# Quantised attention: five staggered chains of tiles, attention steps twenty tiles apart, and the zero point as one float32r product of stacked parts

### What does this kernel compute?

```python
def _layernorm(x, axis=-1, eps=1e-05):
    m = jnp.mean(x, axis=axis, keepdims=True)
    v = jnp.var(x, axis=axis, keepdims=True)
    return (x - m) / jnp.sqrt(v + eps)
...
        B, S, H = (1, 1024, 2048)
        NH, NKV, HD = (32, 8, 128)
        GS = 128
        WBITS = 4
        ZERO = float(2 ** (WBITS - 1))

        def _dequant_matmul(x, qw, scales):
            w = (qw.astype(jnp.float32) - ZERO) * jnp.repeat(scales, GS, axis=0)
            return x @ w
...
        b, s, _ = hidden_states.shape
        q = _dequant_matmul(hidden_states, qw_q, scales_q).reshape(b, s, NH, HD).transpose(0, 2, 1, 3)
        k = _dequant_matmul(hidden_states, qw_k, scales_k).reshape(b, s, NKV, HD).transpose(0, 2, 1, 3)
        v = _dequant_matmul(hidden_states, qw_v, scales_v).reshape(b, s, NKV, HD).transpose(0, 2, 1, 3)
        cos, sin = _rope_tables(s, hidden_states.dtype)
        q = _apply_rope(q, cos, sin)
        k = _apply_rope(k, cos, sin)
        rep = NH // NKV
        k = jnp.repeat(k, rep, axis=1)
        v = jnp.repeat(v, rep, axis=1)
        scores = jnp.einsum('bhqd,bhkd->bhqk', q, k) / math.sqrt(HD)
        causal = jnp.tril(jnp.ones((s, s), dtype=bool))
        scores = jnp.where(causal[None, None], scores, jnp.finfo(scores.dtype).min)
        attn = jax.nn.softmax(scores.astype(jnp.float32), axis=-1).astype(q.dtype)
        ctx = jnp.einsum('bhqk,bhkd->bhqd', attn, v)
        ctx = ctx.transpose(0, 2, 1, 3).reshape(b, s, NH * HD)
        return _dequant_matmul(ctx, qw_o, scales_o)
...
    x = x + _L0_xattn_ref(_layernorm(x, axis=-1), pos_BxS, ..., ctx_1024, ...)
    x = x + _L0_attn_ref(_layernorm(x, axis=-1), L0_attn_scales_q, ..., L0_attn_qw_o)
    x = x + _L0_ffn_ref(_layernorm(x, axis=-1), L0_ffn_base_w, L0_ffn_base_b, L0_ffn_A, L0_ffn_B, L0_ffn_router_w)
```

### What does the change do?

The order of the tiles becomes a table: up to five sets are under way at a time, each begins and ends at its own place, and the output chains begin while q sets still run. The attention steps stand 20 tiles apart from the second on, and the context sums of a step follow the scores of the next. For the zero point, scale rows and row sums are each split into a float32r high part and the rest; the parts are stacked on 64 partitions (128 for the output), so that one float32r product gives all four cross terms. GpSimd splits the rows in five portions; the rows are loaded four times repeated (1.5 MB for q, k and v in place of 768 KB, 1 MB for the output in place of 256 KB). The load of the router's weights, which takes the place of those rows, is issued after the output's zero-point products and no longer after the last q set's.

```diff
@@ -66,22 +66,18 @@
 SETS = [(m, i) for m, count in (("v", 2), ("k", 2), ("q", NKV)) for i in range(count)]
 N_QKV = len(SETS)
 O_CHAINS = D // NT
-O_PAIRED = NH - REP
 
 
 def g_order():
 
-    for first in range(0, N_QKV, 4):
-        for k in range(KD):
-            for c in range(first, first + 4):
-                yield c, k
-    for h in range(O_PAIRED):
-        for c in range(O_CHAINS):
-            yield N_QKV + c, h
-    for pair in range(0, O_CHAINS, 2):
-        for h in range(O_PAIRED, NH):
-            for c in range(pair, pair + 2):
-                yield N_QKV + c, h
+    begin = [0.0, 0.2, 0.4, 0.6, 0.8, 65, 73, 81, 89, 97, 138, 152, 166, 178, 192, 200]
+    end = [64, 72, 80, 88, 96, 136, 150, 164, 178, 190, 212, 226, 311, 314, 319, 320]
+    tiles = []
+    for c, (b, e) in enumerate(zip(begin, end)):
+        steps = KD if c < N_QKV else NH
+        tiles += [(b + (e - b) * (k + 0.5) / steps, c, k) for k in range(steps)]
+    for _, c, k in sorted(tiles):
+        yield c, k
 
...
@@ -1192,19 +1188,27 @@
         s = Stage(nc, ctx, "g_")
         banks = s.banks
         ar = Arena(nc, "g_", env["after_parts"], env["tables_at"])
-        SN = ar.shared("SN", env["early"], EARLY_BYTES)
+        ROWS_EARLY = EARLY_BYTES // (4 * P)
+        SN = [ar.shared("SN0", env["early"], EARLY_BYTES), ar.sb("SN1", [P, N_QKV * 2 - ROWS_EARLY, P])]
+        SNR = [ar.over(f"SN{n}", f"SNR{n}", [P, SN[n].shape[1], P], F32R) for n in range(2)]
+        SNO = ar.over("SN0", "SNO", [P, O_CHAINS, NT])
+        SNOR = ar.over("SN0", "SNOR", [P, O_CHAINS, NT], F32R)
+        high_rows = ar.sb("high_rows", [P, 8, P], F32R)
         xn = env["H"]
         norm = Norm(s, ar, R, xn, env["row_stats"])
         low = Arena(nc, "g_low_", env["parts_at"], env["after_parts"])
         XH = low.sb("XH", [P, KD, P], F16)
         XL = low.sb("XL", [P, KD, P], F16)
-        ST, STO, SNO, rt, mask, sel = env["tables"]
+        ST, STO, rt, mask, sel = env["tables"]
         INV = low.sb("INV", [P, N_QKV, KD, 4])
         INVO = low.sb("INVO", [P, 4 * O_CHAINS, NH])
         OUT = [low.sb(f"OUT{n}", [P, 4, P]) for n in range(O_CHAINS)]
         pick = ar.sb("pick", [P, 160], F16)
-        XS = ar.sb("XS", [P, P])
+        pick_x = ar.sb("pick_x", [P, KD - 1 + P], F16)
+        XS = ar.sb("XS", [P, P], F32R)
+        XS_high = ar.sb("XS_high", [P, P], F32R)
         CS = ar.sb("CS", [P, P])
+        CS_scaled = ar.sb("CS_scaled", [P, P])
         KT = ar.sb("KT", [P, NKV, P])
         V = ar.sb("V", [P, NKV, P])
...
 
         V_MAX, V_SCALES, V_SCALED, O_INVERTED = 3, 9, 13, 14
 
-        CHAIN_BANKS = 6
+        CHAIN_BANKS, FIRST_SETS = 6, 5
         score_bank, value_bank = banks[CHAIN_BANKS:]
...
         def wait_ratios(eng, n):
 
             c, k = G_ORDER[n]
-            if k == 0 and c in (V_SETS[0], V_SETS[1], Q_SETS[0], Q_SETS[1], N_QKV, N_QKV + 1):
-                eng.wait_ge(ratios_done, 1 + (c >= Q_SETS[0]) + (c >= N_QKV))
+            if k == 0:
+                eng.wait_ge(ratios_done, 1 + (c >= FIRST_SETS) + (c >= N_QKV))
 
...
@@ -1322,6 +1330,15 @@
 
         def turned(c):
             return turns[(c - K_SETS[0]) % len(turns)]
+
+        def rows_of(c):
+
+            at = c // 2 * 4
+            part = SNR[at // ROWS_EARLY]
+            return part[64 * (c % 2):64 * (c % 2) + 64, at % ROWS_EARLY:at % ROWS_EARLY + 4, :]
+
+        def sums_for(c):
+            return XS[64 * (c % 2):64 * (c % 2) + 64, :]
 
         def run(eng, tile, hooks):
 
...
                 found.setdefault(at, []).append(fn)
             return found
 
-        SUM_ROWS, COPY_SUMS = 40, 46
-        ENDED = {c: 4 * KD * (c // 4 + 1) for c in range(N_QKV)}
-        ZERO = {c: ENDED[c] + (0, 1, 2, 2)[c % 4] for c in range(2, N_QKV)}
-        ROTATE = {c: ENDED[c] + (1, 2, 3, 3)[c % 4] for c in range(2, N_QKV)}
-        V_TURN, V_COPY, V_STEP = (68, 74), (71, 77), 80
+        SUM_ROWS, COPY_SUMS, SPLIT_SUMS = 40, 46, 50
+        ENDED = {c: TILE_AT[c, KD - 1] + 1 for c in range(N_QKV)}
+        ZERO = {c: ENDED[c] + 3 for c in range(2, N_QKV)}
+        ROTATE = {c: ENDED[c] + 4 for c in range(2, N_QKV)}
+        V_TURN, V_COPY, V_STEP = (ENDED[0] + 4, ENDED[1] + 4), (ENDED[0] + 7, ENDED[1] + 7), ENDED[1] + 10
         Q_RATIOS = 12
-        FIRST_SCORES, APART = 4 * KD * 2 + 6, 16
-        SCORES, MAX, EXP, INVERT, NORMALISE, TURN, COPY, VALUES, HIGH, LOW, SUM, SUM_ADD = 0, 1, 4, 8, 10, 14, 16, 19, 21, 24, 26, 29
-        ROUTER = ENDED[N_QKV - 1] + 8
+        AT_SCORES = (106, 142, 162, 182, 202, 222, 242, 262)
+        SCORES, MAX, EXP, INVERT, NORMALISE, TURN, COPY, VALUES, HIGH, LOW = 0, 1, 4, 8, 10, 14, 16, 19, 21, 24
+        LOAD_O_ROWS = ENDED[7] + 12
 
         def step(i, k):
 
-            return FIRST_SCORES + APART * i + k
-
-        SUMS_SCALED, ZERO_O = step(NKV - 1, SUM_ADD + 2), step(NKV - 1, SUM_ADD + 6)
+            return AT_SCORES[i] + k
+
+        SUM = [step(i + 1, 10) for i in range(NKV - 1)] + [step(NKV - 1, 26)]
+        SUM_ADD = [at + 3 for at in SUM]
+        SUMS_SCALED, ZERO_O = SUM_ADD[-1] + 2, SUM_ADD[-1] + 8
+        ROUTER = ZERO_O + 10
 
         bc = lambda ap: ap.unsqueeze(1).broadcast_to([ap.shape[0], REP, P])
         flat = lambda ap: ap.rearrange("p a n -> p (a n)")
 
         @block.sync
         def _(sp):
-            sp.dma_start(SN[:, 0:12, :], t["g_scale_rows"]).then_inc(rows_loaded, 16)
+            sp.dma_start(SN[0][:, :, :], t["g_scale_rows"][:, 0:ROWS_EARLY, :]).then_inc(rows_loaded, 16)
+            sp.dma_start(SN[1][:, :, :], t["g_scale_rows"][:, ROWS_EARLY:, :]).then_inc(rows_loaded, 16)
             st.load(sp, "g")
 
...
             norm.pool(pool)
-
-            for n, part in enumerate((slice(0, 4), slice(4, N_QKV))):
+            pool.memset(pick_x[:, :], 0.0).then_inc(pool_set, 1)
+            pool.wait_ge(pool_set, 7)
+            for r in range(P // KD):
+                pool.memset(pick_x[:, KD * r + KD - 1:KD * r + KD], -ZERO_POINT / CODE_SCALE).then_inc(pool_set, 1)
+
+            def split_rows(n):
+
+                if n < 3:
+                    pool.wait_ge(rows_loaded, 2 * 16)
+                    row, to = SN[n // 2][:, n % 2 * 8:n % 2 * 8 + 8, :], SNR[n // 2][:, n % 2 * 8:n % 2 * 8 + 8, :]
+                else:
+                    pool.wait_ge(o_rows_loaded, 16)
+                    part = slice((n - 3) * 2, (n - 3) * 2 + 2)
+                    row, to = (x[:, part, :].rearrange("p a (b c) -> p (a b) c", c=P) for x in (SNO, SNOR))
+                lows = sel[:, NKV + 2 * (n >= 3) + 1:NKV + 2 * (n >= 3) + 2].unsqueeze(2).broadcast_to([P, 8, P])
+                if n:
+                    pool.wait_ge(rows_steps, 3 * n)
+                pool.tensor_copy(high_rows[:, :, :], row).then_inc(rows_steps, 1)
+                pool.wait_ge(rows_steps, 3 * n + 1)
+                pool.tensor_tensor(high_rows[:, :, :], high_rows[:, :, :], lows, ALU.mult).then_inc(rows_steps, 1)
+                pool.wait_ge(rows_steps, 3 * n + 2)
+                pool.tensor_tensor(to, row, high_rows[:, :, :], ALU.add).then_inc(rows_steps, 1)
+
+            for n, part in enumerate((slice(0, FIRST_SETS), slice(FIRST_SETS, N_QKV))):
                 pool.wait_ge(ratio_steps, 3 * n + 3)
                 pool.tensor_tensor(ST[:, part, 0:KD - 1, :], ST[:, part, 0:KD - 1, :], INV[:, part, 1:KD, :], ALU.mult)\
...
@@ -1381,23 +1424,37 @@
                     pool.tensor_copy(ident16[:, :], ident[:, :]).then_inc(mask_set, 1)
                     pool.tensor_copy(mask16[:, :], mask[:, :]).then_inc(mask_set, 1)
                     st.load_codes(pool, RING)
-            for j in range(RING + 1, RING + 8):
+            st.load_codes(pool, RING + 1)
+            split_rows(0)
+            for j in range(RING + 2, RING + 5):
+                st.load_codes(pool, j)
+            split_rows(1)
+            for j in range(RING + 5, RING + 8):
                 st.load_codes(pool, j)
 
             def add_turned(c):
                 pool.wait_ge(rope_mult, ropes_until(c))
                 pool.tensor_tensor(rotated(c), rotated(c), turned(c)[:, :, :], ALU.add).then_inc(rope_added, 1)
 
-            for c in K_SETS:
-                add_turned(c)
-
-            for j in range(RING + 8, RING + 14):
+            for j in range(RING + 8, RING + 10):
+                st.load_codes(pool, j)
+            add_turned(K_SETS[0])
+            st.load_codes(pool, RING + 10)
+            add_turned(K_SETS[1])
+            st.load_codes(pool, RING + 11)
+            add_turned(Q_SETS[0])
+            split_rows(2)
+            for j in range(RING + 12, RING + 14):
                 st.load_codes(pool, j)
             pool.wait_ge(v_steps, O_INVERTED)
             pool.tensor_tensor(STO[:, :, 0:NH - 1], STO[:, :, 0:NH - 1], INVO[:, :, 1:NH], ALU.mult).then_inc(ratios_done, 1)
             for j in range(RING + 14, CODE_SLOTS):
                 st.load_codes(pool, j)
-            for c in Q_SETS:
+            for c in Q_SETS[1:5]:
```

(95 more changed lines are left out.)

### What does the profiler show before the change?

One profiled execution on the slowest core, in us unless ns is written; L12 is line 12 of the kernel. 1 busy time (PEld: TensorE's weight loads), 2 busy tenths in 40 slices (PEclk: granted clock), 3 DMA queues, 4 the chain that ended last, 5 costly groups with the idle time before them and its releaser, 6 DMA issues. The chain is left out here.

```text
span 479.4 us, 9771 instructions; the slowest of 8 cores (469.1 to 479.4 us)
## 1 busy us (share of the span) xinstructions
PE 395.5 (82%) x3878; PEld 339.9 (71%) x3878; DVE 351.2 (73%) x528; ACT 270.0 (56%) x814; POOL 120.0 (25%) x137
## 2 busy tenths in 40 slices
PE   3939796766879858799997988888888899849996
PEld 2828686755657757798786888877888878747564
DVE  2887618467965889778789877777776767687795
ACT  1536622535756316474785378862888967427471
POOL 0453002467866411201111310013000000040652
PEclk9968799779979979798999799985999999999999
DMA  7999950415999999999999999999999995310001
GB/s 190 336 345 307 340 185 1 139 46 49 78 84 86 85 109 116 87 85 87 86 89 88 85 116 121 135 136 140 137 141 139 142 262 155 113 55 1 1 0 45
DMA packets 20433, 59.23 MB, mean 124 GB/s; under 512 B 5522, under 2 KB 6034, under 8 KB 20132
## 3 DMA queue, kind: packets, MB, share of 16 engines
q0 software_dynamic: 5760, 20.97, 52.1%
q1 hardware_dynamic: 11394, 36.55, 23.5%
q10 hardware_dynamic: 3234, 1.09, 1.0%
HBM read 120.99 MB, written 0.52 MB: 253 GB/s over the span
## 5 line engine op out<-in xcount | busy, mean ns | idle before, releaser
L1638 PE MATMUL g_bank<-g_low_XH,ring 128*128 128x128 f16 x768 | 96.9, 225 | 12.5 <-DVE g_bank L1432 9.5
L1552 ACT ACTIVATE g_bank<-g_bank,tables_ST 128x128 f32<-128x128 f32 x284 | 78.7, 363 | 45.6 <-PE g_bank L1639 45.0
L1639 PE MATMUL g_bank<-g_low_XL,ring 128*128 128x128 f16 x768 | 96.6, 225 | 0.0
L1432 DVE TENSOR_TENSOR g_bank<-g_bank,tables_ST 128x512 f32<-128x512 f32 x119 | 78.5, 693 | 22.4 <-PE g_bank L1639 21.1
L1638 PEld LDWEIGHTS g_bank<-g_low_XH,ring 128*128 128x128 fp8e4 x768 | 76.5, 101 | 19.0 <-DVE g_bank L1432 11.9
L304 POOL TENSOR_TENSOR WL<-ring,WH 128x512 fp32r<-128x512 f32 x49 | 66.6, 1370 | 68.1 <-ACT WH L295 68.0
L295 ACT ACTIVATE WH<-ring 128x512 fp32r<-128x512 f32 x105 | 62.6, 628 | 30.1 <-PE f_bank L326 10.9
L1639 PEld LDWEIGHTS g_bank<-g_low_XL,ring 128*128 128x128 fp8e4 x768 | 77.6, 101 | 1.2 <-issue 1.0
L304 DVE TENSOR_TENSOR WL<-ring,WH 128x512 fp32r<-128x512 f32 x56 | 59.5, 1099 | 19.8 <-ACT WH L295 19.8
L1432 DVE TENSOR_TENSOR g_bank<-g_bank,tables_STO 128x512 f32<-128x512 f32 x78 | 53.0, 696 | 27.6 <-PE g_bank L1639 26.9
L1552 ACT ACTIVATE g_bank<-g_bank,tables_STO 128x128 f32<-128x128 f32 x184 | 51.5, 371 | 28.7 <-PE g_bank L1639 28.4
(11 more groups left out here) (332 smaller groups left out, 739.2 us busy)
## 6 DMA issues: line engine op xcount, KB each, us to landing
ring<-in_g_stream POOLq DMA_DIRECT2D x40, 512.0 KB, 87.3
ring<-in_m_stream SPq DMA_DIRECT2D x26, 512.0 KB, 19.0
ring<-in_f_stream SPq DMA_DIRECT2D x24, 512.0 KB, 20.5
ring<-in_a_stream SPq DMA_DIRECT2D x8, 512.0 KB, 16.1
residual<-in_x SPq DMA_DIRECT2D x4, 256.0 KB, 5.8
early<-in_a_read SPq DMA_DIRECT2D x1, 1024.0 KB, 11.6
early<-in_m_read SPq DMA_DIRECT2D x1, 1024.0 KB, 5.0
early<-in_g_scale_rows SPq DMA_DIRECT2D x1, 768.0 KB, 13.9
```

Of the source, the lines that this page charges most:

```text
L1432: dve.tensor_tensor(scaled_to(c, k), blocks4(chain_bank(c)[:, :]), ratio(c, k).unsqueeze(2).broadcast_to([P, 4, P]), ALU.mult).then_inc(sc ...
L1552: last = act.activation(dst[:, j, :], src[:, j, :], ACT.Copy, scale=ratio(c, k)[:, j:j + 1])
L1638: pe.matmul(bank[:, cols], codes[:, cols], high[:, k, :], start=k == 0 and j == 0, stop=False, skip_group_check=True)
L1639: mm = pe.matmul(bank[:, cols], codes[:, cols], low_part[:, k, :], start=False, stop=True, skip_group_check=True)
```

### How fast was the old version?

| | |
|---|---|
| measured, median of 3 runs | 481.1 us (479.95 to 481.79) |
| profiled execution, its own time | 481.28 us |
| its span on the slowest core (core 1) | 479.4 us |
| spans of the 8 cores | 469.1 to 479.4 us |
| mean granted TensorE clock, core 1 | 0.911 |
| TensorE busy | 395.5 us (82%) |
| VectorE busy | 351.2 us (73%) |
| ScalarE busy | 270.0 us (56%) |
| GpSimd busy | 120.0 us (25%) |
| quantised stage, first tile to last scaled bank (core 1) | 172 to 417 us |

### What happened to the run time?

Faster: a run takes 2.6% less time than it did.

The change makes the kernel faster: 468.4 us (median of 4 runs, 467.87 to 469.5) against 481.2 us before, a ratio of 0.974 with a 95% interval of 0.9713 to 0.9767, 12.8 us less.

The account below looks back on a forecast made before the run. TensorE was taken to pace the quantised stage, with code transfers as the limit: about 13 us of waits, 8 us of products and 1 or 2 us, less about 1 us, gave about 21 us, capped at 17, taken as 16: 465 us (456 to 477).

Parts of the forecast that it names:

- Step 1: Quantised stage: about 13 us of TensorE's waits go, half of 10.2 us for VectorE's scaling, 7.2 us and most of 2.0 us.
- Step 2: Zero-point products, quantised stage: one float32r pass halves 11.7 us and saves two thirds of 4.5 us, about 8 us together.
- Step 3: Quantised stage: TensorE's clock, for which the prediction gave no term and no size.
- Step 4: End of quantised stage: last codes land near 390 us, stage can't end before about 400 us, gain capped at 17 us.
- The rival, a late router load: Stage after the quantised one: router load takes 66.5 us again, 46 us wait, 511 us; chance of slower 0.10.

### Why the prediction came out right, and which of its steps failed

**The measured cause.** The kernel went from 481.2 to 468.4 us because TensorE has less to do in the quantised stage and does it at a better clock, not because it waits less. From the first tile to the last the stage took 233.7 us before and 221.1 us after in the mean of the cores: 13.7 us less busy time (206.7 to 193.0), and 1 us more idle time (27.0 to 28.0). Of the 13.7 us, 7.7 are zero-point products that became shorter, and the other 6.0 stand beside a clock of 0.980 in place of 0.955. Two parts of the change bring the gain, about half each. With the new order and the old float32 zero point the stage took 227.3 us, 6.4 us less than before; with the float32r zero point and the old order 228.6 us, 5.1 us less. The whole kernel took 0.982 (0.974 to 0.991) and 0.985 (0.981 to 0.989) of the time before, against 0.974 with both; these intervals are too wide to share out the gain more finely.

**Step 1, waits: failed.** The prediction took about 13 us of TensorE's waits as gained: half of those for banks scaled by VectorE, all of those for the low half of the context and most of those ahead of the scores. The last two did go: 7.2 us became 0.5, and the 2.0 us vanished. So did 1.5 us of waits for the rotation's products, which the prediction did not count. But the waits for banks scaled by VectorE, in the mean of the cores and with those ahead of the zero-point products, grew from 12.0 to 16.7 us, and those for ScalarE's from 3.4 to 4.1 us; 1.9 us for GpSimd's addition in the rotation, 1.4 us for the spread factors, 1.2 us for codes and 1.1 us for turned probabilities are new. With the order alone changed the waits for VectorE's banks already stood at 15.2 us: of some 10 us of waits that the order took away some 7 came back elsewhere, and the idle time fell only from 27.0 to 23.6 us. With the shorter products added it is 28.0 us, 4.4 us more. The wait for the spread factors is a price of the split rows: each of the two 8x8 operations of VectorE that make these factors took 0.21 us before and 1.05 and 1.45 us beside GpSimd's splitting. With the order alone, without the splitting, they took 0.21 us, and so they did with the zero point alone, where the splitting did not fall on them (all on core 3). The step took a fifth chain as four tiles' time in which to scale a bank. That helps only where the scaling engine is free. It isn't: VectorE's 179 us of work in the stage stayed, the stage shrank round them, and the attention steps now begin at tile 106 in place of 134, where the values' factors and the first rotations are done as well. No run took the fifth chain and the place of the attention steps apart. How full VectorE was could be read before the change; on core 3 of the kernel before (length; busy us of PE, PEld, DVE, ACT, POOL; clock, DMA share, GB/s):

```profile
225.00:250.00 25.00, 22.39 (x347) 20.04 (x346) 20.89 (x39) 17.53 (x65) 2.64 (x5) 1.00 1.02 86
250.00:275.00 25.00, 21.21 (x241) 19.64 (x239) 21.77 (x31) 10.25 (x39) 7.26 (x7) 0.80 1.03 88
```

and on core 3 after, in three stretches:

```profile
225.00:250.00 25.00, 19.44 (x287) 17.45 (x284) 22.10 (x38) 14.63 (x54) 7.61 (x9) 1.00 1.02 88
250.00:275.00 25.00, 20.51 (x302) 18.43 (x303) 22.16 (x34) 17.69 (x67) 6.57 (x7) 1.00 1.02 88
275.00:300.00 25.00, 19.71 (x282) 17.80 (x279) 20.00 (x35) 16.79 (x66) 3.78 (x3) 1.00 1.00 128
```

In the first two VectorE is now busy 22.1 and 22.2 of 25 us, 88% and 89%, where it was 84% and 87%, and TensorE 19.4 and 20.5. The Trainium skill says in "Perfetto Trace Analysis", under "Identifying the Most-Contended Engine", that for VectorE the share of busy time is a fair measure of how near it is to its limit; here the runs agree. That the load counts was shown by taking it away: with the later code loads halved so that they didn't bind, and two of the three VectorE products of each rotation left out (14.4 us less VectorE work than with the halved loads alone), TensorE's idle time fell from 26.2 to 18.1 us and the stage from 219.2 to 210.7 us.

**Step 2, the shorter products: right in kind, and partly given back.** The prediction counted 8 us for the float32r products; its own terms, half of 11.7 us and two thirds of 4.5 us, give 8.9. It read the 11.7 us on core 1, which did part of these products at half the clock; on core 3 the same group took 9.7 us. The busy time of all zero-point products fell from 17.4 to 9.7 us in the mean, 7.7 us. With this part alone it fell by 9.0 us, but the stage by only 5.1 us, as 3.7 us returned as idle time: TensorE reached the next bank earlier and waited there. The prediction also read the two records of each float32 product as two passes through the array. The Trainium skill states in "FP8 and Floating Point Precision", under "TensorE Precision Notes", that a true FP32 product takes four passes. The trace does not speak against it. With 512 columns a float32 product is busy for 4.5 / 4 = 1.12 us and one in float32r for 1.9 / 4 = 0.48 us, but both figures include the passage through the array. From the start of such a product to the start of the next one are 1.05 us in float32 (385.26 to 386.31 us, core 3 before) and 0.32 us in float32r (388.71 to 389.03 us, core 3 after), and float32r products of 512 columns that follow one another in another stage start 0.23 us apart (438.85, 439.08, 439.31 us, core 3 before). So the number of records is not the number of passes. With 128 columns the gain is small: 9.7 / 40 = 0.24 and 6.6 / 40 = 0.17 us of busy time per product.

**Step 3, the clock: left out of the sum.** The prediction had no term for the clock. The granted clock of the stage rose from 0.955 to 0.980 in the mean of the cores. Before, four sets ended together, and VectorE had four rotations at once. On core 1 of the kernel before, its operations in order of time (start, us, line, operation):

```profile
319.31 0.70 DVE L1432 TENSOR_TENSOR g_bank<-g_bank,tables_STO 128x512 f32<-128x512 f32 x1 [1.92 <-PE g_bank L1639]
319.91 0.68 DVE L1487 TENSOR_TENSOR g_QR<-g_bank,tables_rope 128x512 f32<-128x512 f32 x1
...
323.44 0.69 DVE L1489 TENSOR_TENSOR g_turn<-g_bank,tables_rope 64x512 f32<-64x512 f32 x1
325.47 0.70 DVE L1432 TENSOR_TENSOR g_bank<-g_bank,tables_STO 128x512 f32<-128x512 f32 x1 [1.34 <-PE g_bank L1639]
326.20 0.69 DVE L1487 TENSOR_TENSOR g_QR<-g_bank,tables_rope 128x512 f32<-128x512 f32 x1
...
329.74 0.68 DVE L1489 TENSOR_TENSOR g_turn<-g_bank,tables_rope 64x512 f32<-64x512 f32 x1
```

and the engines and the clock in the same stretch:

```profile
315.00:320.00 5.00, 3.60 (x43) 3.20 (x41) 2.55 (x6) 4.21 (x17) 0.00 (x0) 1.00 1.03 143
320.00:325.00 5.00, 5.00 (x33) 4.36 (x32) 4.04 (x7) 1.12 (x4) 2.06 (x2) 0.50 1.00 135
325.00:330.00 5.00, 3.85 (x33) 3.52 (x30) 4.42 (x7) 1.63 (x5) 1.74 (x2) 0.50 1.05 141
330.00:335.00 5.00, 4.11 (x34) 3.85 (x35) 2.99 (x6) 0.62 (x3) 1.26 (x1) 0.64 1.00 144
```

In 10 us VectorE scales two banks; TensorE issues 33 products in each 5 us, where it issued 43 in the 5 us ahead, and runs at 0.50, its lower level of 1.2 GHz. It is not waiting from 320 to 325 us: it is busy throughout, at half the clock, and 16 of the 33 are records of float32 zero-point products. This dip lasted longest on cores 1, 2 and 6 (mean clock from 310 to 340 us of 0.77, 0.77 and 0.83, and 0.94 on the other five), and these were the three slowest, with spans of 478.0 to 479.4 us against 469.1 to 474.0. What the dip costs can be read between cores of the kernel before: on the three with the long dip the stage took 235.7 us in the mean, 209.8 of them busy, and on the other five 232.5 and 204.9. After the change the same 30 us stand at 1.00 on all eight cores, and so they do with the order alone changed; with the zero point alone changed, in the old order, the dip stayed (0.77 on seven cores, 0.83 on one). It is the order that takes it away; the spans after run from 462.4 to 466.1 us: the slowest fell by 13.3 us, the mean by 10.7 us. With the order alone changed the busy time of the stage fell by 3.0 us though its zero-point products cost 1.3 us more than before (17.4 to 18.7 us); the clock is the likely reason, which no run took by itself.

**Step 4, the codes as the cap: it is there, but it was not what held the gain down.** The prediction let the last codes land near 390 us and capped a gain of 21 us at 17. After the change the last codes landed at 395.4 us in the mean, 7.4 us later than before and 5 us later than foreseen. Four cores wait 0.7 to 4.3 us for codes, and halving the later code loads took only 1.9 us off the stage (221.1 to 219.2) and gave 0.970 of the time before in place of 0.974, with intervals that overlap. So without this cap the gain would have been 14.5 us of the stage and not 21. With VectorE's work lightened and the codes whole, the waits for codes were 4.8 to 13.0 us and the kernel took 472.5 to 475.2 us: there the codes set the end, although they also came 5.5 us later than in the kernel after.

**The rival, a late router load: did not come.** It took 23.2 us in place of 66.5, issued at 392.4 us for a use at 418.8 us. By then the codes were nearly through.

So the time was hit, in part by luck, with a sum whose largest term was wrong: 13 us of waits were counted as gained, and the idle time rose by 1.0 us. The cap of 17 us kept that term from being taken at its full size, and 6 us of busy time that went with the better clock, which was not in the sum, made up for part of it. The first tile also starts 2.3 us later (178.3 to 180.6 us in the mean of the cores); whether that belongs to the change stays open, as with either part alone it starts at 179.7 or 179.8 us, and the single cores differ by up to 8 us.

### What carries over to other kernels?

Before a wait for another engine's result is counted as gained by more chains or more distance, read how busy that engine is in that very stretch: here, with VectorE busy for 84 to 89% of it, most of the wait moved and didn't go. Cut the stage from its first to its last tile on every core and split its length into busy and idle: together with the granted clock this tells whether less work, a better clock or fewer waits made the gain. Look for the next limit, here the arrival of the codes, ahead of the change, and when an experiment lightens the first limit, lighten the second one with it, or its time shows nothing.

### What was not expected of the hardware?

- A float32 product with 16 partitions and 128 columns costs 0.24 us of TensorE in two records; one in float32r with 64 partitions, which carries all four cross terms, 0.17 us. The gain is a third at 128 columns and more than a half at 512 (1.12 to 0.48 us). These are busy times, with the passage through the array in them.
- A wait of TensorE can cost more than its length: behind the standstill from 394 to 398 us on core 7 the clock of the next 4 us was 0.61. Yet on core 3 after the change 2.62 us busy of 5 (260 to 265 us) were followed by a clock of 1.00.
- GpSimd's splitting took some 26 us of that engine (50.2 - 24.0 us in the stage), in operations of 1.0 to 2.3 us. VectorE's large scaling operations, which read PSUM, kept their 0.69 us beside it, but two 8x8 operations on SBUF alone took 1.05 and 1.45 us in place of 0.21. On core 3 of the kernel after, VectorE and then GpSimd in order of time:

```profile
248.00 1.05 DVE L1514 TENSOR_SCALAR g_spread<-identity,g_vtop 8x8 f32<-8x8 f32 x1
...
249.58 1.45 DVE L1516 TENSOR_SCALAR g_spread<-identity,g_vtop 8x8 f32<-8x8 f32 x1
```

```profile
248.01 1.03 POOL L1413 CAST g_high_rows<-g_SN 128x1024 fp32r<-128x1024 f32 x1
249.12 1.89 POOL L1415 TENSOR_TENSOR g_high_rows<-g_high_rows,tables_sel 128x1024 fp32r<-128x1024 f32 x1
```

Each of the two ends within 0.1 us of the end of the GpSimd operation that runs beside it (249.05 and 249.04, 251.03 and 251.01 us). The Trainium skill calls the port pair that the two engines share on SBUF an exclusive lock on which the loser fully blocks ("SBUF — State Buffer", "Terms"). The second pair agrees with that: GpSimd began 0.46 us ahead, and VectorE ended with it. In the first pair the two began within 0.01 us of one another, so which came first can't be read.
